# A fused layer on eight cores: the opening written out, and the last chunks' rows kept in the first finished expert's place

### Which function is being tuned?

```
def _layernorm(x): return (x - mean(x)) / sqrt(var(x) + 1e-5)
def attn(x, ...):               # 16 heads of 64, 2 key/value heads, window of 256 rows
    q, k, v = x @ Wq + bq, x @ Wk + bk, x @ Wv + bv
    scores = q . k over idx[s] = s-128 .. s+127;  probs = softmax(scores)
    return (probs . v) @ Wo + bo
def ffn(x, gate_w, expert_w):   # 8 experts of 1024x1024, each row goes to one
    chosen = argmax(x @ gate_w.T);  return x + x @ expert_w[chosen].T
xn = _layernorm(x)
return x + attn(xn) * silu(ffn(xn))        # x is [2, 8192, 1024] f32
```

### What was edited?

In the opening, the loop starts at T = 0, and what stood in the negative steps is written out: TensorE does the three transposes, then the three key/value projections, then the first two quarters of the first query projection; ScalarE casts the first piece of a half of the query weights ahead of the key/value evictions, and the next one behind the third eviction; VectorE casts its piece of the first half behind the third transposed copy, and that of the second half behind the second row maximum of tile 0, instead of ahead of it. The statistics of chunk 3 come before the first query eviction.

In the second stage, the first 8192 columns of `W` (expert 0) take, once 16 chunks are through, the gathered rows of chunks 21 and 22 and the silu results of chunks 16 to 21, eight places of 1024 columns. The gathers of 21 and 22 are issued right behind that of 20. The tiles of x move on by four places (x 0 to 3 in the place of expert 1, x 12 to 15 in that of expert 0), and their loads wait for those two gathers and for one chunk more than before.

```diff
+        late = [W[:, i * 1024:(i + 1) * 1024] for i in range(8)]
-        x_t = [W[:, t * 2048:(t + 1) * 2048].bitcast(F32) for t in range(NT)]
+        x_t = [W[:, (t + 4) % 16 * 2048:((t + 4) % 16 + 1) * 2048].bitcast(F32) for t in range(NT)]
...
-        STEPS = [(T, s) for T in range(-4, 17) for s in range(8)]
-        piece = {}
+        STEPS = [(T, s) for T in range(17) for s in range(8)]
+        piece = {("x", ch): ch for ch in range(3)}
...
+        LATE, LAST = 16, NS - 2
+        def chunk_in(c):
+            return late[c - LAST] if c >= LAST else xr[c % NXR]
+        def chunk_landed(c):
+            return (s_xl[c - LAST], 16) if c >= LAST else (s_xr[c % NXR], 16 * (c // NXR + 1))
+        def chunk_out(c):
+            return late[2 + c - LATE] if LATE <= c < NS - 1 else gst[c % 2]
...
 # sync_program
+            E.wait_ge(s_xl[0], 16)
+            E.wait_ge(s_xl[1], 16)
             for t in range(10):
                 if t % 4 == 0:
-                    E.wait_ge(s_z, 16 + t // 4)
+                    E.wait_ge(s_z, 17 + t // 4)
                 load_xt(t)
-            E.wait_ge(s_gw[0], 16 * ((NS + 1) // 2))
-            E.wait_ge(s_gw[1], 16 * (NS // 2))
+            E.wait_ge(s_gw[0], 16 * (LATE // 2))
+            E.wait_ge(s_gw[1], 16 * (LATE // 2))
+            E.wait_ge(s_gl, 16 * (NS - LATE))
             for t in range(NT):
                 load_gt(t)
-                if t == 4:
-                    E.wait_ge(s_z, 19)
                 if 4 <= t < 10:
                     load_xt(t + 6)
...
 # gpsimd_program, gather(c)
-                if c >= NXR:
+                if c >= LAST:
+                    E.wait_ge(s_z, LATE)
+                elif c >= NXR:
                     E.wait_ge(s_zx, c - NXR + 1)
...
 # scatter(c)
-                                     in_=gst[c % 2], in_offset=None).then_inc(s_gw[c % 2], 16)
+                                     in_=chunk_out(c), in_offset=None).then_inc(s_gl if c >= LATE else s_gw[c % 2], 16)
...
             for c in range(NS):
-                if c + NXR < NS:
+                if c + NXR < LAST:
                     gather(c + NXR)
+                if c + NXR == LAST - 1:
+                    gather(LAST)
+                    gather(LAST + 1)
                 scatter(c)
...
 # tensor_program
+            for ch in range(3):
+                ln_transposes(ch)
+            for ch in range(3):
+                kv_proj(ch)
+            q_proj(0, 0)
+            q_proj(0, 1)
             for T, s in STEPS:
...
 # vector_program
             ln_stats(2)
+            ln_out(0)
             ln_apply(2)
+            ln_out(1)
+            ln_out(2)
+            cast_wq(0)
+            ln_stats(3)
+            q_out(0, 0)
             for T, s in STEPS:
-                if (T, s) in ((-1, 4), (0, 1)):
-                    cast_wq(T + 1)
...
                 if T == 0 and s == 1:
+                    cast_wq(1)
                     q_out(0, 1)
...
 # scalar_program, ffn_silu(c)
-                if c >= 2:
+                if 2 <= c < LATE:
                     E.wait_ge(s_gw[c % 2], 16 * (c // 2))
-                E.activation(out=gst[c % 2], in_=sg[c % 2], func=AF.Silu).then_inc(s_g, 1)
+                elif c == NS - 1:
+                    E.wait_ge(s_gw[c % 2], 16 * (LATE // 2))
+                E.activation(out=chunk_out(c), in_=sg[c % 2], func=AF.Silu).then_inc(s_g, 1)
 
             ln_std(0)
             ln_std(1)
-            ln_std(2)
...
             E.copy(out=w_k, in_=kv_raw[:, 0:1024]).then_inc(s_cg, 1)
+            ln_std(2)
             E.copy(out=w_v, in_=kv_raw[:, 1024:2112]).then_inc(s_cg, 1)
+            cast_wq(0)
+            kv_out(0)
+            kv_out(1)
+            ln_std(3)
+            kv_out(2)
+            cast_wq(1)
             for T, s in STEPS:
-                if (T, s) in ((-1, 4), (0, 1)):
-                    cast_wq(T + 1)
```

More of the change, by code:

```diff
@@ L188, in build_program @@
         s_xr = [sem(f"s_xr{i}") for i in range(NXR)]
+        s_xl = [sem("s_xl0"), sem("s_xl1")]
+        s_gl = sem("s_gl")
         s_z = sem("s_z")
@@ L342, in gather @@
                     E.wait_ge(s_xw[1], 128)
-                if c >= NXR:
+                if c >= LAST:
+                    E.wait_ge(s_z, LATE)
+                elif c >= NXR:
                     E.wait_ge(s_zx, c - NXR + 1)
-                E.indirect_dma_start(out=xr[c % NXR], out_offset=None, in_=xn_d,
-                                     in_offset=IndirectOffsetOnAxis(gat_i[:, c:c + 1], 0)).then_inc(s_xr[c % NXR], 16)
+                E.indirect_dma_start(out=chunk_in(c), out_offset=None, in_=xn_d,
+                                     in_offset=IndirectOffsetOnAxis(gat_i[:, c:c + 1], 0)).then_inc(chunk_landed(c)[0], 16)
             def scatter(c):
@@ L500, in ffn_transposes @@
                 n = piece["f", c]
-                E.wait_ge(s_xr[c % NXR], 16 * (c // NXR + 1))
+                E.wait_ge(*chunk_landed(c))
                 E.wait_ge(*copied(n - 2))
@@ L504, in ffn_transposes @@
                     ins = E.transpose(psT[:, bank(n) + hb * 128:bank(n) + (hb + 1) * 128],
-                                      xr[c % NXR][:, hb * 128:(hb + 1) * 128], id_bf)
+                                      chunk_in(c)[:, hb * 128:(hb + 1) * 128], id_bf)
                 ins.then_inc(s_tr, 1)
@@ L579, in tensor_program @@
                     kv_proj(T + 3)
-                if s >= 4 and 0 <= T + 1 < NT and (T >= 0 or s < 6):
+                if s >= 4 and T + 1 < NT:
                     q_proj(T + 1, s - 4)
@@ L635, in ln_out @@
                 E.wait_ge(s_tr, n + 1)
+                if ch == 2:
+                    E.wait_ge(s_kv, 1)
                 E.tensor_copy(out=xnT[ch % 2], in_=psT[:, bank(n):bank(n) + 1024]).then_inc(s_tb[n % 2], 1)
@@ L789, in ffn_add @@
                 E.wait_ge(s_z, c + 1)
-                E.wait_ge(s_xr[c % NXR], 16 * (c // NXR + 1))
+                E.wait_ge(*chunk_landed(c))
                 if c >= 2:
                     E.wait_ge(s_g, c - 1)
-                E.tensor_tensor(out=sg[c % 2], in0=psA[:, (c % 2) * 1024:(c % 2) * 1024 + 1024], in1=xr[c % NXR],
+                E.tensor_tensor(out=sg[c % 2], in0=psA[:, (c % 2) * 1024:(c % 2) * 1024 + 1024], in1=chunk_in(c),
                                 op=ALU.add).then_inc(s_zx, 1)
@@ L853, in vector_program @@
                     probs_out(u - 1)
-                if s == (7 if T == -1 else 2) and 3 <= T + 4 < NCH:
+                if s == 2 and T + 4 < NCH:
                     ln_stats(T + 4)
@@ L982, in scalar_program @@
                     exps(u, i)
-                if s == (7 if T == -1 else 4) and 3 <= T + 4 < NCH:
+                if s == 4 and T + 4 < NCH:
                     ln_std(T + 4)
```

### What does the profiler show before the change?

One profiled execution on the slowest core, in us unless ns is written; L12 is line 12 of the kernel. 1 busy time (PEld: TensorE's weight loads), 2 busy tenths in 40 slices (PEclk: granted clock), 3 DMA queues, 4 the chain that ended last, 5 costly groups with the idle time before them and its releaser, 6 DMA issues.

```text
span 441.0 us, 11714 instructions; the slowest of 8 cores (428.5 to 441.0 us)
## 1 busy us (share of the span) xinstructions
PE 356.4 (81%) x3994; PEld 245.2 (56%) x3994; DVE 293.5 (67%) x521; ACT 205.4 (47%) x438; POOL 176.2 (40%) x128
## 2 busy tenths in 40 slices
PE   0555878899888888888987655999999975999993
PEld 0444666677666676677766544555555432555551
DVE  4325778888888789888898983344444431377676
ACT  1323777778877687777876554222222112100000
POOL 0005531544325433354433212056655311249664
PEclk9996999999999999999999985999999996999998
DMA  8970099495994958949798199348983999399984
GB/s 233 329 269 25 29 159 175 99 172 141 161 197 105 179 108 159 224 92 164 136 130 133 27 127 206 81 144 173 217 209 117 184 212 251 139 260 340 338 302 190
DMA packets 43721, 76.48 MB, mean 173 GB/s; under 512 B 19985, under 2 KB 20114, under 8 KB 43026
## 3 DMA queue, kind: packets, MB, share of 16 engines
q0 software_dynamic: 13152, 30.94, 39.2%
q1 hardware_dynamic: 27776, 36.22, 30.3%
q10 hardware_dynamic: 2738, 8.59, 5.7%
HBM read 71.80 MB, written 18.61 MB: 205 GB/s over the span
## 4 chain that ended last, share of the span: by engine, by line
PE 56%; DVE 13%; ACT 9%; issue 9%; DMA 8%; DVEq 2%; another core or an unknown queue 1%; POOL 0%; ACTq 0%; SPq 0%; POOLq 0%
PE psA L529 14%; PE psB L419 10%; ACT PP L944 8%; DVE nmx L642 6%; PE psP L450 6%; PE psA L554 5%; PE psA L433 4%; DMA QX<-xn_d,QX 4%; PE psB L554 3%; PE psP L554 3%; DMA g_d<-VO,QX 2%; PE psP L504 2%; DMA W<-x_halo 2%; PE psB L397 2%; PE psB L402 2%
## 5 line engine op out<-in xcount | busy, mean ns | idle before, releaser
L944 ACT ACTIVATE PP<-psA,nmx 128x288 bf16<-128x288 f32 x256 | 113.0, 502 | 47.0 <-DVE nmx L642 46.0
L642 DVE TENSOR_REDUCE nmx<-psA 128x2 f32<-128x576 f32 x128 | 94.7, 749 | 13.6 <-PE psA L438 11.7
L304 POOL TENSOR_SCALAR QX<-X,stats,rstd 128x1024 bf16<-128x1024 f32 x14 | 52.9, 3778 | 111.3 <-ACT rstd L921 111.3
L529 PE MATMUL psA<-W,QX 128*128 x368 | 84.7, 385 | 0.9 <-issue 0.9
L419 PE MATMUL psB<-QX,W 128*128 128x128 bf16 x1024 | 70.9, 225 | 11.7 <-ACT W L908 7.1
L419 PEld LDWEIGHTS psB<-QX,W 128*128 128x128 bf16 x1024 | 62.0, 101 | 12.8 <-issue 12.7
L954 ACT COPY PP<-psP 128x768 bf16<-128x768 bf16 x64 | 52.0, 813 | 21.6 <-PE psP L450 17.8
L433 PE MATMUL psA<-KV,QX 64*128 64x288 bf16 x256 | 38.3, 293 | 24.8 <-ACT PP L944 23.4
L529 PEld LDWEIGHTS psA<-W,QX 128*128 128x128 bf16 x368 | 35.7, 99 | 40.4 <-issue 3.2
L450 PE MATMUL psP<-c_bf,PP 128*128 128x128 bf16 x576 | 50.4, 226 | 4.1 <-ACT PP L944 4.1
L450 PEld LDWEIGHTS psP<-c_bf,PP 128*128 128x128 bf16 x576 | 33.8, 100 | 17.9 <-issue 5.1
(11 more groups left out here) (121 smaller groups left out, 509.7 us busy)
## 6 DMA issues: line engine op xcount, KB each, us to landing
W<-expert_t POOLq DMA_DIRECT2D x8, 2048.0 KB
W<-x_halo SPq DMA_DIRECT2D x20, 512.0 KB, 17.7
y<-W ACTq DMA_DIRECT2D x15, 512.0 KB, 9.0
X<-x_halo SPq DMA_DIRECT2D x14, 512.0 KB, 8.0
W<-wq SPq DMA_DIRECT2D x4, 1024.0 KB, 17.8
xn_d<-QX SPq DMA_DIRECT2D x16, 256.0 KB, 4.8
W<-g_d SPq DMA_DIRECT2D x16, 256.0 KB, 16.1
PP<-wo POOLq DMA_DIRECT2D x8, 256.0 KB
```

The source lines that it names most:

```text
L304: E.tensor_scalar(out=xnbf[ch % 2], in0=x_ch[ch], scalar1=stats2[:, (ch % 2) * 2:(ch % 2) * 2 + 1], scalar2=rstd[:, ch % 2:ch % 2 + 1], op ...
L529: ins = E.matmul(z[:, half * 512:half * 512 + 512], xT[c % 2][:, hb * 128:(hb + 1) * 128], w, start=(hb == 0), stop=(hb == HB - 1))
L642: E.reduce_max(nmx[:, (k % 4) * 2:(k % 4) * 2 + 2], psA[:, at:at + 1024].rearrange("p (a b) -> p a b", a=2)[:, :, 0:288], axis=AX, negate= ...
L944: ins = E.activation(out=P[w % 2][:, g * 1152 + i * 288:g * 1152 + (i + 1) * 288], in_=psA[:, at + g * 512:at + g * 512 + 288], func=AF.Ex ...
```

### How long did it take before?

| what | before |
|---|---|
| median time of 3 runs | 445.3 us (444.7 to 445.69) |
| time of the profiled execution | 442.56 us |
| its span on the slowest core (core 3) | 441.0 us |
| spans of the eight cores | 428.5 to 441.0 us |
| busy: TensorE matmul, VectorE, ScalarE, GpSimd | 81%, 67%, 47%, 40% |
| chain that ended last: TensorE, VectorE, ScalarE, issue, DMA | 56%, 13%, 9%, 9%, 8% |

### Faster or slower?

Faster: a run takes 3.0% less time than it did.

The changed kernel took 432.8 us (median of four executions; 431.3 to 433.0 in the three compared) against 445.5 us before, 12.7 us less: a ratio of 0.970, with a 95% interval of 0.965 to 0.975.

What follows compares the result with a forecast made beforehand. TensorE was taken to set the time nearly everywhere. The opening's 8 us plus the expert stage end's 9.9 made about 18 us, less 2 for other cores, giving 429 us, range 422 to 437.

Steps and rivals of the forecast that it cites:

- the 2 us taken off it: Deduction from the summed gain, because other cores have less to win and one of them will set the end.
- The opening: Opening up to the first query projection, where TensorE waits for evictions and query-weight casts: claimed worth 8 us.
- first half of the query projection 6 us earlier: Opening: it can start near 22.5 us, behind the key/value projections, instead of 28.44; claimed 6 us.
- second half 7: Opening: second half of the first query projection starts near 31 us instead of 37.99; claimed 7 us.
- 1 for a higher clock: Opening: with fewer holes the clock may rise earlier, shortening the 3.57 us for 32 matmuls; counted as 1 us.
- third key/value projection: Opening: claimed to start about 3.3 us earlier than 23.56, near 20.3, and to end near 22.5.
- at 25 as estimated: Opening: estimated time in us by which the weights of the second half of the query projection have landed.
- The end of the expert stage: From chunk 18 to the output projection: removing silu's scatter wait and the transposes' gather wait claimed worth 9.9 us.
- five chunks follow at 3.9 us each: End of the expert stage: from chunk 18 at 349.13 us, five chunks every 3.9 us would end at 368.6.
- behind the expert stage TensorE is full: Output stage: claimed the end moves forward with the output projection's start, unless the gated rows come late.
- The slower outcome that was named, 449 us: Unthrottled scatters of chunks 16 to 22 delay gated rows some 20 us, stalling the output projection's fifth tile; slower: chance 0.04.

### Why was the prediction right or wrong?

The range of 422 to 437 us held the measured 432.8 us, and the direction was right. The forecast was 429, a gain of 16.3 us from 445.3; measured were 12.7. The main cause of the gain is in TensorE's waits. In the opening the first half of the query projection no longer waits for its weights' cast, and the second, which still waits, starts earlier: 7.2 us at the first query eviction (32.4 to 25.2 us, mean of the cores). At the end of the expert stage the waits for gathers and scatters are gone: 6.8 us (96.5 to 89.7). With the opening alone in it the kernel took 434.3 to 437.5 us, a ratio of 0.977 to the one before (0.954 to 0.9995); with the changes of the expert and output stages alone 436.7 to 442.9 us, a ratio of 0.992 (0.986 to 0.997). The main cause of the missing part is that the output stage, 62.7 to 63.3 us on every core before, takes 62.8 to 68.7 us after, because the gated rows come late: on the slowest core the chain that ended last, TensorE's work alone before, goes through the last scatter (7.65 us) and one load of gated rows (27.07 us). That the forecast still came within 4 us owes something to luck, for the 2 us taken off it were meant for other cores' smaller gain and not for this.

- The opening was forecast at 8 us: first half of the query projection 6 us earlier, second half 7, and 1 for a higher clock. Measured on the slowest cores of the two traces: 5.9 us (28.44 to 22.56) and 6.75 us (37.99 to 31.24). The clock did rise: the first 32 matmuls took 1.96 in place of 3.57 us. The faster clock also made up for the third key/value projection, which started 2.2 us earlier (23.56 to 21.37) and not 3.3. But the second half then waited 4.82 us, for weights that landed near 29.7 us and not at 25 as estimated, and behind that wait its 32 matmuls took 3.22 us, with the granted clock at 0.50 from 31 to 33 us, its lower level. So the term was right in kind and 1 us too large, and of 7.2 us at the first query eviction 5.7 were left at the first expert matmul. The late landing is the trace's: VectorE's cast was released by that transfer. The trace of before hints at it, for there the DMA was busy until 30 us (share 0.98 from 28 to 30 us, 0.16 from 30 to 32).
- The end of the expert stage was forecast at 9.9 us on the slowest core, by letting five chunks follow at 3.9 us each. That step was right: all cores came to 88.3 to 91.8 us from the first to the last expert matmul, and the slowest core of before had needed 99.4, so 8 to 11 us. Some 1.7 us of it are clock: behind the wait of 5.50 us for a gather the last 32 expert matmuls had taken 8.80 us, at a granted clock of 0.77 (369.0 to 378.5), and take 7.07 now. Two us were taken off the sum for cores with less to win; the mean core won 6.8.
- The step that failed is the sentence that behind the expert stage TensorE is full, "so the end moves with it, unless the gated rows come late". They came late. VectorE waited 14.9 us for them on the slowest core, where it had waited 3.5, and that core's output stage took 68.7 us. With the changes of the expert and output stages alone the stage took 66.1 us on the mean core, so it needs no earlier opening. With 3.1 MB of x less it took 63.7 us, and with the same bytes but the gated tiles ahead of those of x 65.0 us, and the repeated waits were gone. So the repeated waits arise because gated rows from the sixth tile on stand in the queue behind tiles of x needed from the eleventh on, on a DMA that is full (share 1.00 to 1.03 at 306 to 333 GB/s). The kernel before had the same order, and there VectorE waited 0 to 5.9 us for them by core and the stage kept its 62.7 to 63.3 us. What changed is the bytes that are left: the stall that was taken away in the expert stage had also been time for transfers. By the GB/s of the windows, mean of the eight cores, the 30 us up to the last expert matmul moved 7.4 MB before and 5.7 after, and the 62 us behind it 16.5 and 18.4.
- The slower outcome that was named, 449 us, had this mechanism and a size that was too large: it put the gated rows some 20 us later; measured were 4.8 us from the start of the output projection (11.3 against 6.5), a TensorE wait of 1.37 us at the fifth tile, and up to 6 us at the end.

On the order in a queue, "DMA: Bandwidth & Descriptors" of the Trainium skill (section "Queues, rings and completion order") says that each of the engines takes a queue's descriptors in the order of its ring. The run with the gated tiles first agrees: VectorE's waits for them were 2.2 to 3.8 us by core, where the changed kernel on the same chip had 4.1 to 14.6.

On who gets the bandwidth, "HBM Reference" of the Trainium skill (section "Specifications (TRN2)") says that two cores share a domain, and that a core streaming alone measures well above its share, about 425 GB/s against 358. The trace fits a shared bandwidth, without showing which cores form a pair: core 0 of the changed kernel, whose last expert matmul came at 357.2 us, 7.4 us ahead of core 1, moved 390 GB/s between 374 and 385 us and finished its output stage in 63.1 us, while core 6, level with core 7 (362.7 and 361.6), moved 333 and 306 between 385 and 412 us, less than the page's share, and took 68.7.

```profile
374.00:385.00 11.00, 10.95 (x52) 5.77 (x52) 9.25 (x8) 0.00 (x0) 11.00 (x5) 1.00 1.01 390
385.00:397.00 12.00, 11.95 (x56) 6.28 (x56) 8.37 (x7) 0.00 (x0) 9.18 (x5) 1.00 1.04 378
```

These windows are those of core 0: the DMA is as full as on core 6, but it moves more, and TensorE does not wait.

What stays open: why the attention stage gave back 1.1 us on the mean core (7.2 at the first query eviction, 6.2 at the last, with rounding; with the opening alone it gave back 0.1), and how much of the output stage's growth is the late last scatter alone; no run took the scatter's wait away by itself. That the kernel is faster when the loads of x are not held back for the last two gathers (429.2 and 429.3 us, without a ratio) is not shown either.

### What carries over to other kernels?

A stall of the compute engine can be the time in which transfers catch up; before it is counted as won, add up the bytes that pass in it and ask which stage they run into, and whether that stage's DMA is already full. In a queue that is full, put the loads in the order in which they are needed; here that took away the repeated waits, though not all of the growth. And read a stage's length on every core: 62.7 to 63.3 us on the eight cores said that TensorE set it, 62.8 to 68.7 that something else did.

### What did the hardware show that was not expected?

The same eight key/value matmuls of 128 columns took 1.01 us before (at 23.56) and 0.62 us after (at 21.37), though the windows around both print a granted clock of 1.00. The 32 of the query projection that follow took 3.57 and 1.96 us: 0.112 us each, which by 128 columns is near the rate of the lower of the two levels, 1.2 GHz, and 0.061 us, nearer that of 2.4 GHz. The trace tells why the windows do not show it: its first record of the clock, at 1.00, starts at 32.03 us on the slowest core of before and at 20.29 us on that of after, and where there is no record the column prints 1.00. Groups of eight such matmuls that lie ahead of the first record took 1.01 to 1.06 us and those behind it 0.61 to 0.63, until the clock fell again, and so on the other cores. These first records start at 20.0 to 42.4 us by core before and at 20.3 to 22.6 after. In the changed kernel TensorE had worked from 17.2 us on with hardly a hole; in the one before it had waited 0.94 us ahead of the eight and 2.74 us ahead of the 32. That these holes delayed the rise is not shown, for two other cores of the kernel before, with the same holes, had their first record at 20.0 us. Before and after:

```profile
20.00:30.00 10.00, 6.32 (x55) 5.37 (x54) 1.82 (x2) 2.98 (x7) 0.00 (x0) 1.00 0.99 363
```

```profile
20.00:25.00 5.00, 4.52 (x67) 3.86 (x67) 3.69 (x6) 1.40 (x6) 0.00 (x0) 1.00 1.00 329
25.00:35.00 10.00, 3.80 (x42) 3.49 (x43) 2.97 (x5) 4.08 (x10) 4.81 (x2) 0.66 0.61 228
```

One scatter of 128 rows took 2.9 us from its issue until the load that waits for it was issued, while the DMA had little to do (382.10 to 384.96 us before, DMA share 0.21 from 378 to 385), and 7.7 us on a full one (366.47 to 374.20 after, share 0.97 from 363 to 374).
